# Other first and last orders in a cross-attention and expert-FFN kernel: first projections in fp32, two batches' inputs loaded ahead of the FFN weights

### What does this kernel compute?

```python
h = layernorm(x, axis=-1)                       # over the 1024 positions
q, k, v = Wq @ h + bq, Wk @ ctx + bk, Wv @ ctx + bv
# 8 heads of 16 channels; query t sees keys t-8 .. t+7 (zero padded)
dots = einsum('bhdt,bhdtw->bhtw', q, k_win) * 16 ** -0.5
x = x + Wo @ einsum('bhtw,bhdtw->bhdt', softmax(dots), v_win) + bo
y = layernorm(x, axis=-1)                       # rows of 1024
w_full = top-2 of softmax(y @ gate_w.T) over 8 experts, renormalised
x = x + sum_e w_full[:, e] * (y @ lora_A[e].T @ lora_B[e].T)     # rank 64
```

### What does the change do?

- Batch 0: q, k and v are taken from the unsplit operands by plain fp32 matmuls (two for each of q, k, v in the source), so neither its x nor its ctx is split.
- The queue of loads is reordered: the attention weights stand before ctx of batch 0, the small constants before the first FFN piece, and x and ctx of batch 1 before the FFN pieces 2 to 8. x of batch 1 has a buffer of its own for that (the idle `k_sb[1]`), x of batch 2 goes to `raw` as soon as q of batch 0 is done, ctx of batch 2 to `xn2`. The loads of the first three batches have their own semaphores, and so has each piece's low part.
- The orders of all five engines in `head` are new. The low parts of pieces 1, 2 and 3 go from GpSimd to VectorE.
- 34 warm-up matmuls instead of 60, and 28 small ones behind the second chunk of scores.
- In `tail`, the second half of the up product of batch 30 stands behind the transposes of h of batch 31, and batch 31 keeps the parts of its h in `w_split`.

```diff
             def load_x(b):
-                if b.c >= 1:
-                    sp.wait_ge(xn_lo, b.count(1, 0))
-                if b.c >= 3:
-                    sp.wait_ge(ctx_lo, b.count(1, 0))
-                sp.dma_start(raw[:], x[row]).then_inc(x_in, 16)
+                if early(b) and b.c == 2:
+                    sp.wait_ge(q_done, 1)
+                elif not early(b):
+                    sp.wait_ge(xn_lo, b.count(1, -1))
+                    sp.wait_ge(ctx_lo, b.count(1, -1))
+                sp.dma_start(x_of(b), x[row]).then_inc(first_x[b.c] if early(b) else x_in, 16)
...
             def head(b0, b1, b2, b3):          # queue of loads
                 load_x(b0)
-                load_ctx(b0)
                 sp.dma_start(consts[:], consts_in).then_inc(consts_in_sbuf, 16)
                 load_piece(0)
-                load_piece(1)
+                load_ctx(b0)
                 (bias, ident, mask)
+                load_piece(1)
+                load_x(b1)
+                load_ctx(b1)
                 load_piece(2)
                 load_piece(3)
                 load_piece(4)
                 load_piece(5)
+                load_x(b2)
                 load_piece(6)
                 load_piece(7)
-                load_ctx(b1)
+                place_v(b0)
+                load_ctx(b2)
                 load_piece(8)
-                load_x(b1)
-                place_v(b0)
-                load_x(b2)
                 load_resid(b0)
-                load_ctx(b2)
                 place_v(b1)
                 load_x(b3)
                 load_ctx(b3)
...
+            def project_first(bank, which, source):
+                for n in range(2):
+                    half = slice(n * HALF, (n + 1) * HALF)
+                    last = nc.tensor.matmul(bank[:, half], attn[:, which * P:(which + 1) * P],
+                                            source[:, half], start=True, stop=True)
+                return last
...
             def head(b0, b1, b2, b3):          # TensorE
-                warm_up(60)
-                first_masks()
+                warm_up(34)
                 project_k(b0, None)
                 project_q(b0, None)
+                first_mask(0)
                 project_v(b0, (k_out, b0.count(1, 1)))
                 scores_chunk(b0, 0)
+                first_mask(1)
                 scores_chunk(b0, 1)
+                keep_warm(28)
                 scores_chunk(b0, 2)
                 project_q(b1, (q_out, b0.count(2, 2)))
...
             def head(b0, b1, b2, b3):          # GpSimd
                 rows_norm(0, ln1_step, (rstd1, shift1), b0)
-                context_lo(b0)
-                normal_lo(b0)
-                split_lo(1)
-                split_lo(2)
                 rows_norm(0, ln1_step, (rstd1, shift1), b1)
-                split_lo(3)
+                context_lo(b1)
+                weights_norm(b0, 0)
                 normal_lo(b1)
...
             def tail(last, old):               # TensorE
                 pe.wait_ge(ht_lo, old.count(1, 1))
-                for n in range(2):
-                    for e in range(EK):
-                        up(old, n, e)
+                for e in range(EK):
+                    up(old, 0, e)
                 pe.wait_ge(xt_lo, last.count(2, 2))
                 for n in range(2):
                     for f in range(FK):
                         down(last, n, f)
                 pe.wait_ge(h_done, last.count(2, 2))
                 transposes(bank_c, h_sb, range(EK)).then_inc(ht_done, 1)
+                for e in range(EK):
+                    up(old, 1, e)
                 pe.wait_ge(ht_lo, last.count(1, 1))
...
             def tail(last, old):               # VectorE
                 rows_lo(last, 1)
                 add_mixture(old, 0)
-                add_mixture(old, 1)
                 choose_experts(last)
                 gate_experts(last)
                 weigh_experts(last, 0)
                 weigh_experts(last, 1)
                 inner_lo(last)
+                add_mixture(old, 1)
                 add_mixture(last, 0)
                 add_mixture(last, 1)
```

More of the change, by code:

```diff
@@ L161, in build @@
         weights_in = [sem(f"weights_in{n}") for n in range(9)]
-        weights_hi, weights_lo = sem("weights_hi"), sem("weights_lo")
+        weights_hi = sem("weights_hi")
+        weights_lo = [sem(f"weights_lo{n}") for n in range(9)]
         bq_ready = sem("bq_ready")
@@ L166, in build @@
         prob_zero = sem("prob_zero")
-        x_in, ctx_in = sem("x_in"), [sem("ctx_in0"), sem("ctx_in1")]
+        x_in, ctx_in = sem("x_in"), sem("ctx_in")
+        first_x = [sem(f"first_x{b}") for b in range(3)]
+        first_ctx = [sem(f"first_ctx{b}") for b in range(3)]
         resid_in = [sem("resid_in0"), sem("resid_in1")]
@@ L211, in first, with early, x_of @@
             return isinstance(b.j, int) and b.j + b.c == 0
+        def early(b):
+            return isinstance(b.j, int) and b.j == 0 and b.c <= 2
         def ctx_of(b):
-            if isinstance(b.j, int) and b.c <= 1:
-                return (prob_t[:, 0:T], xn2[:])[b.c]
+            if early(b):
+                return (prob_t[:, 0:T], xn2[:], xn2[:])[b.c]
+            return raw[:]
+        def x_of(b):
+            if early(b):
+                return (raw[:], k_sb[1][:, PAD_LEFT:PAD_LEFT + T], raw[:])[b.c]
             return raw[:]
@@ L221, in ffn_bank, with inner_parts @@
             return bank_c if isinstance(b.j, int) and b.j == 0 and b.c == BATCHES - 1 else bank_a
+        def inner_parts(b):
+            return w_split if isinstance(b.j, int) and b.j == 0 and b.c == BATCHES - 1 else ht_split
         def weights_of(m):
@@ L270, in load_x @@
                 row = b.row(sp)
-                if b.c >= 1:
-                    sp.wait_ge(xn_lo, b.count(1, 0))
-                if b.c >= 3:
-                    sp.wait_ge(ctx_lo, b.count(1, 0))
-                sp.dma_start(raw[:], x[row]).then_inc(x_in, 16)
+                if early(b) and b.c == 2:
[4 more added lines that the diff above has]
+                sp.dma_start(x_of(b), x[row]).then_inc(first_x[b.c] if early(b) else x_in, 16)
             def load_ctx(b):
                 row = b.row(sp)
-                if b.c >= 2:
-                    sp.wait_ge(xn_lo, b.count(1, 1))
-                sp.dma_start(ctx_of(b), ctx[row]).then_inc(ctx_in[b.parity], 16)
+                if early(b) and b.c == 2:
+                    sp.wait_ge(ctx_lo, 1)
+                elif not early(b):
+                    sp.wait_ge(xn_lo, b.count(1, 0))
+                sp.dma_start(ctx_of(b), ctx[row]).then_inc(first_ctx[b.c] if early(b) else ctx_in, 16)
             def load_resid(b):
@@ L355, in _, with first_mask @@
         def _(pe):
-            def first_masks():
+            def first_mask(m):
                 pe.wait_ge(pads_zero, 7)
                 pe.wait_ge(small_in, 16 * 3)
-                for m in range(2):
-                    nc.tensor.matmul(bank_b[m][:], ident[:], mask[:], start=True, stop=False, skip_group_check=True)
+                nc.tensor.matmul(bank_b[m][:], ident[:], mask[:], start=True, stop=False, skip_group_check=True)
             def one_pass(n, dst, st, st_cols, mv, mv_cols, start, stop):
@@ L438, in up @@
             def up(b, n, e):
-                last = product(ffn_bank(b)[:, n * HALF:(n + 1) * HALF], ht_split,
+                last = product(ffn_bank(b)[:, n * HALF:(n + 1) * HALF], inner_parts(b),
                                slice(e * P, (e + 1) * P), up_split,
@@ L445, in up @@
                     last.then_inc(up_done, 1)
-            def bank_of(b):
-                return bank_a if first(b) else bank_c
+            def project_first(bank, which, source):
[4 more added lines that the diff above has]
+                return last
             def project_q(b, free):
                 pe.wait_ge(xn_done, b.count(1, 1))
-                pe.wait_ge(xn_lo, b.count(1, 1))
                 if first(b):
-                    pe.wait_ge(weights_lo, 1)
+                    pe.wait_ge(weights_in[0], 16)
+                    project_first(bank_c, 0, raw).then_inc(q_done, 1)
+                    return
+                pe.wait_ge(xn_lo, b.count(1, 0))
+                if b.c == 1:
+                    pe.wait_ge(weights_lo[0], 1)
                 if free:
@@ L463, in project_k @@
             def project_k(b, free):
-                pe.wait_ge(ctx_hi, b.count(1, 1))
-                pe.wait_ge(ctx_lo, b.count(1, 1))
                 if first(b):
-                    pe.wait_ge(weights_lo, 1)
-                if free:
-                    pe.wait_ge(*free)
+                    pe.wait_ge(first_ctx[0], 16)
+                    pe.wait_ge(weights_in[0], 16)
+                    project_first(bank_a, 1, ctx_of(b)).then_inc(k_done, 1)
+                    return
+                pe.wait_ge(ctx_hi, b.count(1, 0))
+                pe.wait_ge(ctx_lo, b.count(1, 0))
+                pe.wait_ge(*free)
                 for n in range(6):
```

(79 more changed lines are left out.)

79 lines of the change are left out of this document (38 added, 41 removed).

### What does the profiler show before the change?

The page is one execution under the profiler, slowest core; times in us unless marked ns, Lnnn a source line. Parts: engine busy times, 40 slices in busy tenths (PEclk is TensorE's granted clock), DMA queues, the critical chain, the costliest instruction groups (busy, mean ns, idle before and its releaser), DMA issues.

```text
span 1030.6 us, 54778 instructions
## 1 busy us (share of the span) xinstructions
PE 997.1 (97%) x24572; PEld 861.7 (84%) x24572; DVE 867.1 (84%) x1889; ACT 582.2 (56%) x812; POOL 433.5 (42%) x373
## 2 busy tenths in 40 slices
PE   6779999999999999999999999999999999999987
PEld 5658888888888888888888888888888888888876
DVE  2778888898888898988898888889888889898872
ACT  6766555555555565555566555556555556565330
POOL 6864434343434444434444443434443434443220
PEclk8899999999999999999999999999999999999998
DMA  7323333312333322333322333331233332232211
GB/s 270 87 67 83 86 106 106 104 54 77 87 104 106 106 61 89 86 85 106 106 64 85 86 85 106 106 90 66 79 86 105 106 104 59 92 85 66 65 42 41
DMA packets 157866, 92.49 MB, mean 90 GB/s; under 512 B 139744, under 2 KB 139872, under 8 KB 157664
## 3 DMA queue, kind: packets, MB, share of 16 engines
q1 hardware_dynamic: 157664, 89.25, 29.6%
HBM read 55.16 MB, written 16.78 MB: 70 GB/s over the span
## 4 chain that ended last, share of the span: by engine, by line
PE 92%; DMA 2%; DVE 2%; ACT 1%; issue 1%; POOL 1%; DVEq 0%; POOLq 0%
PE bank_a L366 36%; PE bank_c L366 18%; PE bank_b L416 18%; PE bank_b L395 15%; PE bank_a L425 5%; DMA raw<-x 1%; DMA raw<-ctx 1%; DVE stats L886 0%; POOL x_split L1217 0%; POOL ctx_split L1194 0%; DVE resid_pair L1025 0%; ACT q_diag L693 0%; ACT v_sb L710 0%; ACT ctx_split L723 0%; POOL rstd L1202 0%
## 5 line engine op out<-in xcount | busy, mean ns | idle before, releaser
L416 PEld LDWEIGHTS bank_b<-prob_t,v_diag 64*64 64x64 f32 x4608 | 188.4, 133 | 33.0 <-issue 24.6
L366 PE MATMUL bank_a<-down_split,mid_split 128*128 128x264 f32 (+1 forms) x1488 | 207.6, 289 | 2.3 <-DVE mid_split L1005 2.2
L1188 POOL TENSOR_TENSOR prob<-prob,row_inv 128x512 f32<-128x512 f32 x128 | 134.3, 1050 | 169.0 <-DVE row_inv L975 169.0
L416 PE MATMUL bank_b<-prob_t,v_diag 64*64 64x96 f32 (+2 forms) x4608 | 202.6, 239 | 0.0
L366 PEld LDWEIGHTS bank_a<-down_split,mid_split 128*128 128x128 f32 x1488 | 187.6, 188 | 9.2 <-DVE mid_split L1005 2.9
L395 PEld LDWEIGHTS bank_b<-k_sb,q_diag 32*32 32x32 f32 x16384 | 155.2, 105 | 44.6 <-issue 36.5
L366 PE MATMUL bank_a<-up_split,ht_split 128*128 128x512 f32 x744 | 187.5, 401 | 0.3 <-DVE ht_split L1012 0.3
L395 PE MATMUL bank_b<-k_sb,q_diag 32*32 32x32 f32 x16384 | 170.5, 194 | 11.8 <-issue 7.7
L366 PEld LDWEIGHTS bank_a<-up_split,ht_split 128*128 128x128 f32 x744 | 135.9, 189 | 29.4 <-DVE ht_split L1012 0.7
L1211 POOL TENSOR_TENSOR attn_split<-attn,attn_split 128x1024 fp32r<-128x1024 f32 x32 | 76.1, 2377 | 139.7 <-ACT attn_split L730 139.7
L984 DVE STREAM_TRANSPOSE prob_t<-prob 128x768 f32<-128x768 f32 x128 | 121.5, 950 | 0.9 <-POOL prob L1188 0.9
(11 more groups left out here) (94 smaller groups left out, 1334.4 us busy)
## 6 DMA issues: line engine op xcount, KB each, us to landing
v_diag<-v_t SPq DMA_DIRECT2D x128, 132.0 KB, 3.3
raw<-x SPq DMA_DIRECT2D x32, 512.0 KB, 5.2
resid_pair<-x SPq DMA_DIRECT2D x32, 512.0 KB, 4.8
out<-resid_pair SPq DMA_DIRECT2D x31, 512.0 KB, 2.6
raw<-ctx SPq DMA_DIRECT2D x30, 512.0 KB, 3.2
stage<-down_w SPq DMA_DIRECT2D x2, 528.0 KB, 11.4
q_diag<-up_w SPq DMA_DIRECT2D x2, 512.0 KB, 6.2
prob_t<-up_w SPq DMA_DIRECT2D x2, 512.0 KB, 8.4
```

The costliest lines, as they stand in the source:

```text
L366: return nc.tensor.matmul(dst, st[:, s, st_cols], mv[:, m, mv_cols], start=start and n == 0, stop=stop and n == 2)
L416: last = nc.tensor.matmul(bank_b[2 + m % 2][rows, lo * PW:hi * PW], value_blocks(b)[rows, n, :], prob_t[rows, at:at + (hi - lo) * KT], sta ...
L1188: nc.gpsimd.tensor_tensor(weights_of(m), weights_of(m), row_inv[:, cols].unsqueeze(2).broadcast_to([P, CT, KT]), ALU.mult).then_inc(prob_d ...
```

### What were the times without the change?

| | |
|---|---|
| time, median of 3 | 1033.31 us (1031.46 to 1034.66) |
| profiled execution: time, span | 1032.37 us, 1030.6 us |
| PE (TensorE matmul) busy | 997.1 us, 97% |
| DVE (VectorE) busy | 867.1 us, 84% |
| ACT (ScalarE) busy | 582.2 us, 56% |
| POOL (GpSimd) busy | 433.5 us, 42% |
| PE busy in 0 to 10, 10 to 20, ... 70 to 80 us | 6.30, 6.92, 5.59, 8.98, 7.46, 5.68, 9.40, 8.51 us |
| PE busy in 500 to 530 us | 30.00 of 30 us |
| PE busy in 990 to 1010, 1010 to 1031 us | 16.25 of 20, 15.38 of 21 us |

### Did it help?

About level: a run takes 0.49% less time than it did.

The changed kernel takes 1028.14 us (median of 6, 1026.04 to 1030.51) against 1033.17 us (median of 6) of the kernel before on the same chip. The ratio is 0.9951, with a 95% interval of 0.9934 to 0.9969: 5.0 us faster, where 12.4 were forecast. The time itself lies just inside the range that was given. Run again later on another occasion it took 1026.39 against 1029.83 us, ratio 0.9964 (0.9946 to 0.9982). The profiled execution took 1027.18 us with a span of 1025.3 us, against 1032.37 and 1030.6 us before.

The account below looks back on a forecast made before the run. TensorE was taken to bound the main part, so only the two ends could win: 1033.3 - 10 (head) - 2.4 (tail) = 1020.9 us. The prediction was 1021 us, with a range of 1013 to 1029 us.

Parts of the forecast that it names:

- TensorE bounds the main part, and nothing there changes: Main part: TensorE is busy 30.00 of 30 us and unchanged there, so only the two ends can win.
- The x of batch 1 lands about 10 us sooner: Head: with its own buffer and an early queue place, this load lands near 12 us instead of 21.8 us.
- Batch 0 ran sooner too: Head: batch 0 was to start some 4 us sooner, as it waits for no split.
- The 10 us gained at x go through to the main part: Head: the gain at x of batch 1, and not more, carried to the main part, 10 us.
- VectorE, full in the head, might eat the gain with three more pieces: Head, way to slower: three pieces at 2 to 2.4 us each ahead of batch 0's softmax; 1035 us, chance of slower 0.04.
- The plain fp32 projections of batch 0, feared to be long at a low clock: Head, part of the same way to slower: long fp32 projections help eat the gain; 1035 us, chance of slower 0.04.
- The tail gives 2.4 us: Tail: batch 30's half product fills a wait, 1.4 us; the clock may hold, up to 1.7 us more; 2.4 us counted.

### Why was the prediction too high?

**The main cause.** The changed kernel is 5.0 us faster (ratio 0.9951, 0.9934 to 0.9969), not 12.4. The two traces differ by 5.3 us: 4.6 us come from the tail and 2.4 us from the head, less 1.6 us in the unchanged main part, where executions of one kernel differ by as much. The head was to give 10 us and did not, because TensorE there ran into its own supply of instructions. Its program comes in blocks of 256 instructions over the DMA, and in the first 70 us it stood at such edges for 15.0 us, against 6.4 us before. Three runs, each with one edit of the changed kernel, show that this supply holds the head: with one projection put ahead of a chunk of scores in which such a stop lies, the kernel came to 0.9902 of the time before (0.9874 to 0.9929) and batch 3 to its v transpose 4.7 us sooner; with the 28 small matmuls moved as instructions into the warm-up, to 0.9924 (0.9903 to 0.9945) and 4.9 us sooner; with two loads taken out of the way of one block a stop of 3.0 us was gone and it came to 0.9926 (0.9902 to 0.9951) and 1.9 us sooner, a gain that the timed runs alone do not show. The first two also change the order or the small matmuls' place in the chain, and no run took all stops away, so how much of the missing 7.6 us is the stops and how much the order of TensorE's work was not measured.

**TensorE bounds the main part, and nothing there changes: right for this change, wrong as a rule.** The main part kept its pace, 30.7 us a batch (30.6 before). But that hung on a number I had not looked at. A batch has 1536 instructions, six blocks, so the length of the head fixes where the edges fall in all batches. With the 28 small matmuls left out, 112 instructions fewer in the head, the kernel took 1056.3 us, with a stop of 0.4 to 2.1 us in nearly every batch; with 112 put back in the warm-up, 1021.9 us.

**The x of batch 1 lands about 10 us sooner: right.** With a buffer of its own and an early place in the queue it landed near 10.7 us, 11 us sooner. Batch 0 ran sooner too, its first scores at 13.8 instead of 19.7 us, 5.9 us where 4 were counted.

**The 10 us gained at x go through to the main part: the step that failed.** I carried the 10 us by which this x lands sooner through as the gain, of which 9.05 us were a wait in the chain, and did not ask what would be last once it was gone. The q projection of batch 1, which needs that x, began at 31.2 us, against 29.8 before. Its split x was ready at 22.0 us. Ahead of it in TensorE's order stood two chunks of scores with edge stops of 3.7, 2.3 and 3.0 us in them and 3.3 us of small matmuls. A chunk of scores is 256 instructions in 1.3 us, and at the six stops a block took 5.9, 4.0, 6.7, 3.7, 3.8 and 4.6 us from one edge to the next; so chunks that used to wait for x and masks now waited for instructions. The kernel before had shown it: "issue" stops of 2.4 and 1.1 us in the chain near 40 us. I passed over them.

**VectorE, full in the head, might eat the gain with three more pieces: no.** It took 1.2 to 1.5 us for each of the three pieces, not 2 to 2.4, and it stood idle behind the stopped TensorE (for 4.5 us up to 31.3 us). The plain fp32 projections of batch 0, feared to be long at a low clock, ran at a granted clock of 1.00 and took 1.9 to 2.0 us for each of q, k and v.

**The second half of the head was not weighed at all.** q of batch 2 moved behind the last chunk of scores of batch 1, and so behind the stop of 3.4 us at 51 us. It started at 55.8 us instead of 51.4 before, at a granted clock of 0.59 from 54 to 58 us, and o of batch 0, its residual and k of batch 2 hang on it through one bank. The lead over the kernel before was 6.25 us at the v transpose of batch 1 and 1.07 us at that of batch 2; with this projection ahead of the chunk it was 5.7 us there (6.9 us at batch 1), and the kernel took 1020.2 us.

**The tail gives 2.4 us: the mechanism was right, the size too small by the traces.** The wait of 1.4 us for the low part of h of batch 31 is filled, and the last 24 passes took 5.45 us instead of 7.33, a gain of 1.9 us where up to 1.7 was thought possible and 1.0 counted. The term left out is the product of h of batch 30: its two halves took 3.02 and 2.77 us in place of 6.90 us for both, 1.1 us less, as the granted clock from 1004 to 1008 us was 1.00 instead of 0.60. In the traces the tail gained 4.6 us in all. With the change of the tail alone the kernel took 0.998 of the time before (0.996 to 1.000), which is 2 us, with an interval of 0 to 4: the 2.4 us that were forecast lie in it and the 4.6 us of the traces just beyond it, and the runs do not settle the difference.

### What carries over to other kernels?

"Issue" idle in the middle of a run of equal small matmuls, with no semaphore near, was the sign of a starved instruction stream here: count the instructions between such stops, and if the distance is a multiple of 256, look at the instruction queue's packets and at what else the DMA carries then. Try to spread dense runs of tiny matmuls between long ones, keep bulk loads from going out just when a block is due (and look where the moved loads fall instead: here a new stop of 1.6 us came up), and treat the number of instructions ahead of a periodic part as a parameter of its own: time a few values of it before judging any change that adds or removes instructions there. When a long wait is removed from a chain, the gain is not the wait but its distance to the next constraint, so follow the consumer (here the q projection) and not the load.

### What did the runs show of the hardware?

- TensorE ran out of instructions in this kernel when 193 plus a multiple of 256 instructions of its queue were over, in all eight traces. The packet for a block had 16,384 bytes and took mostly 0.9 to 1.4 us; after a stop the next instruction started mostly 1.2 to 1.5 us after it. At the stops of the changed kernel a block took 3.7 to 4.6 us from edge to edge in four cases, 5.9 us at the first, and 6.7 us (23.80 to 30.54 us) with two loads of 0.5 MB in flight; with these two loads put later that block took 3.7 us.
- With the small matmuls left out, 112 instructions more in the warm-up, in a kernel of 49,408 on TensorE, made 34 us of difference (1056.3 against 1021.9 us). In the two traces, 40.8 us apart, 29.2 us of it lie between batches 3 and 31, where one of them has a stop in nearly every batch, and 11.2 us in the head.
- The unchanged main part took 855.6 to 860.7 us in seven traces, and 855.2 to 856.6 us without its stops at block edges.
- The same head, unchanged, reached batch 3 at 104.97 and at 107.35 us in two executions, so a gain of 2 us there can't be read from one trace.
